# Projection weights of each two heads loaded in 16 parts between GpSimd's sums

## What was changed

The load of a group's projection weights, three transfers of 4096, 4096 and 8192 columns issued one behind the other, becomes 16 transfers of 1024 columns. For the second group (hg 1) all 16 are issued at once, as the three were. For the six groups after it, one is issued after each of GpSimd's sums, as soon as the group that last used the buffer is past (by q, the quarter of a step that the sum belongs to, and by a wait on TensorE's count). The waits of TensorE count 4, 4 and 8 parts in place of one transfer each.

```diff
--- before.py
+++ after.py
@@ -833,11 +833,11 @@
                     else:
                         e.wait_ge(k_ev, 2 * s + i - 5)
                     if t == 0 and hg > 0 and i == 0:
-                        e.wait_ge(q_in[hg % 2], 16 * (hg // 2 + hg % 2))
+                        e.wait_ge(q_in[hg % 2], 64 * (hg // 2 + hg % 2))
                     if t == 0 and hg > 0 and i == 2:
-                        e.wait_ge(k_in[hg % 2], 16 * (hg // 2 + hg % 2))
+                        e.wait_ge(k_in[hg % 2], 64 * (hg // 2 + hg % 2))
                     if t == 0 and hg > 0 and i == 4:
-                        e.wait_ge(vb_in[hg % 2], 16 * (hg // 2 + hg % 2))
+                        e.wait_ge(vb_in[hg % 2], 128 * (hg // 2 + hg % 2))
                     if hg == 0 and t > 1 and i == 0:
                         e.wait_ge(x_in[t], 16)
                     for kt in range(16):
@@ -1357,8 +1357,23 @@
 
 
         def gpsimd_program(e):
-            def load_part(hg, lo, hi, done):
-                e.dma_start(wset[hg % 2][:, lo:hi], wa_h[hg, :, lo:hi]).then_inc(done, 16)
+            def load_piece(n):
+
+                hg, i = 1 + n // 16, n % 16
+                done = (q_in, k_in, vb_in, vb_in)[i // 4][hg % 2]
+                if hg >= 2:
+                    e.wait_ge(pa_mm, 32 * (hg - 1))
+                e.dma_start(wset[hg % 2][:, 1024 * i:1024 * (i + 1)], wa_h[hg, :, 1024 * i:1024 * (i + 1)]
+                            ).then_inc(done, 16)
+
+            n_piece = 0
+
+            def next_piece(q):
+
+                nonlocal n_piece
+                if n_piece < 112 and q >= 16 * (n_piece // 16):
+                    load_piece(n_piece)
+                    n_piece += 1
 
             def load_x(t):
                 e.dma_start(x_fm[t][:, :, :], xt_h[t, :, :, :]).then_inc(x_in[t], 16)
@@ -1367,24 +1382,27 @@
             load_x(2)
             load_x(3)
             e.wait_ge(vb_cast, 4)
-            load_part(1, 0, 4096, q_in[1])
-            load_part(1, 4096, 8192, k_in[1])
-            load_part(1, 8192, 16384, vb_in[1])
-
-            def outer_sums(unit):
+            for _ in range(16):
+                next_piece(0)
+
+            def outer_sums(unit, q):
 
                 b = tb[:, unit % 3, :, :]
                 n = 12 * (unit // 2) + 4 * (unit % 2)
                 e.wait_ge(wd_sgn, 4 * unit + 2)
                 e.tensor_tensor(b[:, 4, :], b[:, 1, :], b[:, 0, :], op=ALU.subtract, saturate=False).then_inc(wd_sum, 1)
+                next_piece(q)
                 e.wait_ge(wd_sgn, 4 * unit + 4)
                 e.wait_ge(wd_sum, n + 1)
                 e.tensor_tensor(b[:, 5, :], b[:, 3, :], b[:, 4, :], op=ALU.subtract, saturate=False).then_inc(wd_sum, 1)
+                next_piece(q)
                 e.tensor_tensor(b[:, 1, :], b[:, 3, :], b[:, 1, :], op=ALU.subtract, saturate=False).then_inc(wd_sum, 1)
+                next_piece(q)
                 e.wait_ge(wd_sum, n + 2)
                 e.tensor_tensor(b[:, 6, :], b[:, 5, :], b[:, 2, :], op=ALU.subtract, saturate=False).then_inc(wd_sum, 1)
-
-            def inner_sums(k):
+                next_piece(q)
+
+            def inner_sums(k, q):
 
                 i, j = (2 * k) % 3, (2 * k + 1) % 3
                 b11, b12 = tb[:, i, :, 0:512], tb[:, i, :, 512:1024]
@@ -1394,23 +1412,19 @@
                 if k > 0:
                     e.wait_ge(ts_out, 48 * k)
                 e.tensor_tensor(ts[:, 0, :, :], b12, b11, op=ALU.subtract, saturate=False).then_inc(wd_sum, 1)
+                next_piece(q)
                 e.wait_ge(wd_sum, n + 1)
                 e.tensor_tensor(ts[:, 1, :, :], b22, ts[:, 0, :, :], op=ALU.subtract, saturate=False
                                 ).then_inc(wd_sum, 1)
+                next_piece(q)
                 e.tensor_tensor(b12, b22, b12, op=ALU.subtract, saturate=False).then_inc(wd_sum, 1)
+                next_piece(q)
                 e.wait_ge(wd_sum, n + 2)
                 e.tensor_tensor(ts[:, 2, :, :], ts[:, 1, :, :], b21, op=ALU.subtract, saturate=False
                                 ).then_inc(wd_sum, 1)
+                next_piece(q)
 
             for s in range(STEPS):
-                if s % 4 == 0 and 2 <= s // 4 + 1 < 8:
-                    hg = s // 4 + 1
-                    e.wait_ge(pa_mm, 8 * s - 6)
-                    load_part(hg, 0, 4096, q_in[hg % 2])
-                    e.wait_ge(pa_mm, 8 * s - 4)
-                    load_part(hg, 4096, 8192, k_in[hg % 2])
-                    e.wait_ge(pa_mm, 8 * s)
-                    load_part(hg, 8192, 16384, vb_in[hg % 2])
                 if s == 28:
                     e.wait_ge(pa_mm, 224)
                     e.dma_start(wo_lo[:, :, :], wo_h[:, 0:8, :]).then_inc(wo_in[0], 16)
@@ -1423,9 +1437,9 @@
                 for q in range(4 * s, 4 * s + 4):
                     if q >= 4 and (q - 4) % 7 == 0 and (q - 4) // 7 < 16:
                         k = (q - 4) // 7
-                        outer_sums(2 * k)
-                        outer_sums(2 * k + 1)
-                        inner_sums(k)
+                        outer_sums(2 * k, q + 1)
+                        outer_sums(2 * k + 1, q + 3)
+                        inner_sums(k, q + 4)
 
             def unit_sums(u):
 
```

## The computation

```python
q, k, v = x @ Wq, x @ Wk, x @ Wv              # 16 heads of 128
beta = sigmoid(x @ Wb)
# causal scan over the tokens, state 128 x 128 per head
o = tril(q k^T) (beta * v) + q state ; state += (beta * v)^T k
x1 = layernorm(x + o @ Wo)
xq = activation_quant(rms_norm(x1))           # 8-bit values
g, u = silu(xq @ sign(W_g).T), xq @ sign(W_u).T      # 8192 wide
y = layernorm(x1 + (g * u) @ sign(W_d).T)
```

## Baseline

| what | value |
| --- | --- |
| median of 3 runs | 3763.02 us |
| the profiled execution, its own time | 3764.15 us |
| its span, core 0 | 3762.6 us |
| spans of the eight cores | 3734.3 to 3762.6 us |
| mean granted TensorE clock, core 0 | 0.964 |
| TensorE busy over the span | 3460.8 us (92%) |
| VectorE, ScalarE, GpSimd busy | 1646.6, 1070.2, 1288.5 us |
| projection weights, 14 transfers | 1024.0 KB each, median 17.3 us from issue to landing |
| projection weights, 7 transfers | 2048.0 KB each, median 30.4 us from issue to landing |

### Profiler output for the unedited kernel

One profiled execution on the slowest core, in us unless ns is written; L12 is line 12 of the kernel. 1 busy time (PEld: TensorE's weight loads), 2 busy tenths in 40 slices (PEclk: granted clock), 3 DMA queues, 4 the chain that ended last, 5 costly groups with the idle time before them and its releaser, 6 DMA issues.

```text
span 3762.6 us, 49445 instructions; the slowest of 8 cores (3734.3 to 3762.6 us)
## 1 busy us (share of the span) xinstructions
PE 3460.8 (92%) x16960; PEld 1606.4 (43%) x16960; DVE 1646.6 (44%) x2374; ACT 1070.2 (28%) x1479; POOL 1288.5 (34%) x518
## 2 busy tenths in 40 slices
PE   6868979779899998999999999999999989999893
PEld 3334434334344443444444444444444434444341
DVE  2111111111113668555555555555555434545664
ACT  2212313223222444333333333333333200000002
POOL 1666758568650005333333333333333200000002
PEclk9889999889999999999999999999999999999997
DMA  9666574765556552444433443334333578879999
GB/s 267 158 130 160 151 156 140 180 149 167 130 124 175 179 180 77 134 125 129 124 123 120 128 126 127 124 128 129 124 129 124 169 250 253 274 252 297 286 283 310
DMA packets 307395, 638.87 MB, mean 170 GB/s; under 512 B 17744, under 2 KB 192336, under 8 KB 287056
## 3 DMA queue, kind: packets, MB, share of 16 engines
q1 hardware_dynamic: 298752, 575.80, 48.8%
q0 software_dynamic: 7200, 58.72, 8.1%
q10 hardware_dynamic: 1200, 1.18, 0.1%
HBM read 496.17 MB, written 181.40 MB: 180 GB/s over the span
## 4 chain that ended last, share of the span: by engine, by line
PE 71%; DMA 10%; SPq 8%; POOL 5%; issue 3%; DVE 1%; DVEq 1%; ACT 1%; POOLq 0%; ACTq 0%
PE pb L976 40%; PE pb L1027 13%; SPq L348 6%; PE pb L855 6%; PE pb L918 6%; PE pb L860 5%; DMA wds<-wd 2%; POOL ts L1402 2%; DMA y<-hrow 2%; DMA tbd<-tb 2%; POOL ts L1396 1%; POOL ts L1398 1%; DMA vbs<-wa 1%; DMA uld<-u 1%; DMA pod<-pp 1%
## 5 line engine op out<-in xcount | busy, mean ns | idle before, releaser
L976 PE MATMUL pb<-xo,ao 128*128 128x512 f16 x4096 | 927.7, 379 | 7.1 <-DVE cc L1186 3.0
L976 PE MATMUL pb<-xt,ao 128*128 128x512 f16 x3072 | 707.7, 380 | 9.0 <-DVE xt L1159 9.0
L1027 PE MATMUL pb<-wb,pa 128*128 128x512 fp8e4 x3136 | 683.4, 381 | 27.3 <-DMA pa<-pod 12.6
L976 PEld LDWEIGHTS pb<-xo,ao 128*128 128x128 bf16 x4096 | 400.8, 98 | 492.9 <-issue 12.2
L855 PE MATMUL pb<-x_fm,wset 128*128 128x512 bf16 x2048 | 478.2, 389 | 53.6 <-DVE u_tok L1074 32.6
L684 ACT ACTIVATE rr<-pb 128x512 f32<-128x512 f32 x384 | 229.2, 597 | 944.8 <-PE pb L976 921.5
L1027 PEld LDWEIGHTS pb<-wb,pa 128*128 128x128 f16 x3136 | 307.8, 98 | 402.9 <-issue 37.6
L860 PE MATMUL pb<-wset,x_fm 128*128 128x512 bf16 x2048 | 466.1, 384 | 2.2 <-DVE wset L1084 2.2
L976 PEld LDWEIGHTS pb<-xt,ao 128*128 128x128 bf16 x3072 | 300.9, 98 | 373.3 <-issue 13.1
L1434 POOL TENSOR_TENSOR ao<-ao 128x1024 bf16<-128x1024 bf16 x64 | 136.1, 2127 | 732.2 <-ACT ao L655 732.2
L855 PEld LDWEIGHTS pb<-x_fm,wset 128*128 128x128 bf16 x2048 | 200.1, 100 | 287.2 <-issue 77.9
(11 more groups left out here) (118 smaller groups left out, 3288.8 us busy)
## 6 DMA issues: line engine op xcount, KB each, us to landing
stg<-wgu SPq DMA_DIRECT2D x256, 512.0 KB, 4.1
wds<-wd SPq DMA_DIRECT2D x128, 512.0 KB, 6.4
pod<-pp SPq DMA_DIRECT2D x63, 896.0 KB, 4.8
pa<-pod SPq DMA_DIRECT2D x26, 2048.0 KB, 12.7
wb<-tbd SPq DMA_DIRECT2D x49, 1024.0 KB, 9.0
tbd<-tb SPq DMA_DIRECT2D x64, 448.0 KB, 7.5
uld<-u SPq DMA_DIRECT2D x96, 256.0 KB, 10.4
tbd<-ts SPq DMA_DIRECT2D x48, 448.0 KB, 7.0
```

The lines of the kernel that those rows point to most:

```text
L976: mm = e.matmul(pb[4 * (g % 2) + bank][:, :], ao[u % 2][:, wk, kt * 128:(kt + 1) * 128], x[:, kt, :], start=start and kt == 0, stop=kt == ...
L1027: mm = e.matmul(pb[bank + j][:, :], pblk[:, kt, j * 128:(j + 1) * 128], wblk[:, kt, :], start=not more and kt == 0, stop=kt == 15, skip_gr ...
```

## A guess before measuring

TensorE was taken to bound the attention stage, with holes where weight loads fall. 3763 us minus 150 for six bursts plus 37 given back in ten blocks made 3650 us, range 3605 to 3715 us.

## Measured

Faster: a run takes 1.3% less time than it did.

The kernel with the change took 3714.73 us (median) against 3762.82 us before, a ratio of 0.9867 with a 95% interval of 0.985 to 0.9884: 1.3% faster. In the profiled execution the slowest core's span went from 3762.6 to 3711.5 us. In some executions of every kernel the cores of one die or of both run at a lower granted clock and take longer; the ratios leave these out, and every trace is read on a core that shows none of it.

The account below looks back on a forecast made before the run.

Parts of the forecast that it names:

- TensorE limits the stage where no load runs: Attention stage: TensorE bounds it without a gap where no weight load runs, 277 matmuls in 50 us, 0.18 us each.
- a load beside a store opens a hole of some 27 us: Large transfers beside the sums' store hold SyncE's queue 26.65 us; ScalarE waits 31.32 us, TensorE 27.23 us.
- Six bursts of about 25 us are at stake: Weight loads in the attention stage: six of seven are spread, so six bursts of about 25 us could go, 150 us.
- What comes back is 37 us: Ten blocks of sums with parts in them each lose 3 to 4 us after the existing slack, 37 us.
- this loop tight: Loop of GpSimd sums, store, ScalarE signs, GpSimd sums: SyncE waited for GpSimd's last sum 15 times, 107.4 us.
- the 7 us more: Store of the sums: up to four parts still go out beside it, so a quarter of 27 us may remain in each.
- a loop without slack: Strongest counter-case: ten blocks each lose 7 us of store and 6.6 us of issues, 136 us; 3749 us, within 2% (chance 0.19).
- Sixteen issues at about 0.55 us: GpSimd: sixteen issues cost about 0.55 us each, most now in the loop of sums, store and signs.
- The first of seven loads still goes out in one go: First weight load: still issued in one go, so only the six others were counted as bursts at stake.

## Looking back

### Why the prediction was wrong

The prediction was 3650 us; the kernel took 3714.73 us. It was to gain 113 us and gained 48 us.

In what follows a block is the time from one store of GpSimd's sums to the next; the stage has 16 such stores, 0 to 15, each of seven transfers on SyncE's queue. Of the weight loads one lies ahead of store 1 and six between store 1 and store 14; the change cuts the first into 16 parts, still issued in one go, and spreads the six others in 96 parts.

- **TensorE limits the stage where no load runs, and a load beside a store opens a hole of some 27 us: right.** In the kernel before, the six blocks that began beside a load were 78.2 us long, the other seven 52.3 us, and TensorE was busy for all 50 us from 440 to 490 us, where no load ran.
- **Six bursts of about 25 us are at stake, 150 us: right.** The blocks give 25.9 us each, 155 us. With the six loads left out altogether the stretch from store 1 to store 14 was 682.8 us in place of 822.2 us (means over the cores), 139 us less.
- **What comes back is 37 us, ten blocks of sums at 3 to 4 us "after the existing slack": this is the step that failed.** Ten blocks had four or five parts beside their store, as forecast. Each lost 10.7 us, 107 us in all, and the three others 8.5 us together. There was hardly any slack to subtract, and the prediction had shown none; it had called this loop tight itself. The store beside four or five parts took 17.7 us in place of 9.3, near the 7 us more that the prediction had put for it, and the block grew nearly by as much: in the four blocks whose parts all went out beside the store, the store took 9.6 us more (18.9 for 9.3) and the block 8.7 us more (61.0 for 52.3). The prediction also named a loop without slack, as the strongest way to the other side, and that is what the chip did; at 136 us for ten blocks it was dearer than the 107 us measured, mainly because only five of the ten carried twelve parts.
- **Sixteen issues at about 0.55 us lie in the tight loop: right in kind.** Eight parts more in a block added 3.9 us (64.9 for 61.0 us) though the stores there were 1.9 us shorter, so 0.5 to 0.7 us each. With parts of 64 columns in the same places, hardly a byte, the 96 issues cost some 0.4 us each.
- **The first of seven loads still goes out in one go, so nothing was put for it: not so.** Cut into parts and still issued in one go, it had the first pair of sums ready 13.6 us earlier on core 0 (137.16 for 150.76 us). In the mean over the cores the change was 17.7 us ahead at store 1 and 56.3 us at store 14, and kept that to the end (2723 us from store 14 on in both kernels). With every load cut but none spread, the lead at store 1 was some 15 us and was gone by store 14 (ratio 1.0001); why, no run took apart.

On core 0 the whole reads: 155.6 us came back, 115.5 us were given up, 16.3 us were gained ahead of store 1, and 5.2 us were lost behind store 14, where the cores differ by several us; together about the 51.1 us between the spans. That the time still lies just inside the upper end of the range, 3715 us, is luck: without the gain ahead of store 1, which no term of the sum contained, it would have been outside.

The main cause of the measured outcome: spreading a load takes away the burst that held the store of the sums for 36 us in six blocks, but the change puts four or five of a load's parts beside the very store that it was to spare, in ten blocks in place of six. With the same 96 parts issued only while no store runs, every block's store took 9.4 us on average and the ratio to before was 0.9683, not 0.9867: some 69 us of the missing gain lie in that place alone by the ratios (give or take 19 us), and 57 us by the traces of the stretch. Moving 64 of 1024 columns from the same places gave 0.9662, so it is the bytes, and not the number of transfers, that hold the store.

Why bytes count there: the DMA engines are nearly full at that moment. Windows of the kernel before (the last columns are clock, DMA share, GB/s), core 0, over a store without a weight load and the loads for the signs that follow it:

```profile
288.00:308.00 20.00, 20.00 (x112) 9.79 (x111) 4.32 (x10) 5.72 (x10) 10.13 (x6) 1.00 0.94 253
```

and of the kernel after in a store with four parts beside it, core 0:

```profile
319.00:339.00 20.00, 18.86 (x109) 9.17 (x106) 1.51 (x4) 3.64 (x6) 10.74 (x9) 1.00 1.08 228
```

The share is 0.94 with no weight load there, while over a whole free stretch (440 to 490 us before) it was 0.53. So it is likely that a part added there pushes something else back; the shares are rough, as one above 1 shows. The Trainium skill, "Trainium Kernel Development and Optimization", section Key Constraints, says that transfers issued from SyncE, ScalarE and GpSimd all run on the same 16 DMA engines and interleave; this trace agrees, since GpSimd's parts lengthened SyncE's store from 9.3 to 17.7 us. The Trainium skill, "DMA: Bandwidth & Descriptors", section "Queues, rings and completion order", adds that an engine takes turns between its queues packet by packet. How these turns are shared no run here settles. Beside a store, GpSimd's queue took 75.7% of the 16 engines' time with a whole load in three transfers, counted as 432 packets (kernel before, 207.1 to 242.7 us, core 0), and 79.1% with the same bytes in 16 transfers issued at once, counted as 2304 packets (191.2 to 229.6 us, core 2). With over five times the packets for the same bytes the store was not through sooner (37.6 us against 35.6 us), which turns by single packets alone would not lead one to expect.

### What to carry to other kernels

When a large background transfer stalls a chain, look for the short moment in which the chain itself needs the DMA engines, and keep the background out of that moment. Here cutting the transfers gave nothing by itself (ratio 1.0001), and spreading the parts over every sum put some into that moment more often, ten times in place of six. The moment was the 9 us after each block of sums, out of 52. Before taking slack off a cost, read the slack from the trace: compare the blocks in which the store was slow with those in which it was not, and see whether the block grows one for one.

### What was not expected of the hardware

- A transfer instruction was held on SyncE's queue while the DMA engines were loaded: 26.65 us for one store of 448 KB in the kernel before, 21.94 us with 16 small parts ahead, about 1.1 us free. In these traces the instructions behind it in that queue, here the weight loads for ScalarE's signs, started only after it.
- 16 transfers of 1024 columns issued by GpSimd in one go took 8.49 us to issue, against 1.65 us for the three large ones with the same bytes, and the kernel's time was the same (ratio 1.0001).
- 96 issues with almost no bytes cost 36.6 us in the stretch between store 1 and store 14 (mean over the cores), less than the 55 us that 96 times 0.57 us make. It fits that an issue beside a store falls into a time in which GpSimd waits anyway (13.16 us in one block of the kernel after); no run took that apart.
